# The first loads reordered and the statistics' pieces redistributed in a fused group norm and depthwise convolution kernel

## The chip, the core and the metric

The kernel runs on one core of a Trainium2 chip. The metric is the device time of one execution in microseconds (us). Engines are called as in the profile: PE (TensorE matmuls), PEld (TensorE weight loads), DVE (VectorE), ACT (ScalarE), POOL (GpSimd), SP (the queue that issues nearly all DMAs).

## The reference

```python
# x: (32, 384, 56, 56) float32
g = x.reshape(32, 32, 12, 56, 56)                 # 32 groups of 12 channels
m, s = g.mean((2, 3, 4)), g.var((2, 3, 4))
v = ((g - m) / sqrt(s + 1e-5)).reshape(x.shape)   # group norm, no affine
out = x + dwconv(v, w77) + dwconv(v, w53) + dwconv(v, w35)
out += dwconv(dwconv(v, w7w), w7h) + dwconv(dwconv(v, w5w), w5h) + (b77 + b53 + b35)
```

All the convolutions are depthwise with zero padding, so the kernel folds them into one 7x7 kernel and one bias per channel.

## The kernel before, in words

An image's 56 rows are cut into four quarters of 14; the 128 partitions hold 32 images x 4 quarters. A channel is then 128 x 784 values, with three halo rows (168 values) above and below in `xin`. The 32 groups of 12 channels are worked off in order, each in three chunks of four channels; `xin` is a ring of three groups. A step is one channel n = 12 g + i of group g.

In step n, PE first transposes the normalised tiles of channel n+2 (nine tiles, L809, and a rest tile, L806), then convolves channel n as matmuls with the banded weights: half 0 (L838 high part, eight matmuls; then L849 low part, four) and half 1 (L838 ten, L842, L849). Half 0 writes a PSUM bank that DVE must first have emptied of channel n-1 (`first_done`, L700); the low parts need DVE's `low` (L693), which takes what ACT's `high` (L570) left over.

DVE's step n: `first_half(n)` (L700), `low(n+2)` (L693), then some pieces of the statistics of the next groups (L665, 21 pieces per group, each 112 values of four channels). In one step of each group it also runs `aggregate` (L670 and L673, the tile `spread`); two steps later PE multiplies `spread` by a 0/1 matrix (L857, in the middle of half 0), and DVE takes the result (L677, L682, L684). ACT takes a root (L557), DVE the reciprocal (L688), POOL scales (`scale_and_shift`, L496 to L506), and POOL then fills the halo rows outside the image (`pads`, L460) before the next group's first channel can be normalised (ACT L563, POOL L468 `normalise_last`; POOL L478 to L489 make the rest tile). POOL also adds half 1 to x (L539, needs `first_done` and ACT's `y`, L576).

How many pieces DVE takes in each step is written out: `upto` is the running total per step, `LATE` = 2 is the step after which `aggregate` comes, and `late` (1 in group 0, else 0) shifts that whole chain. From group 1 on, 16 pieces of the group after next are taken ahead in every group.

Before the steps: ACT and SP load ten small weight arrays; SP loads x by groups and chunks, four DMAs per chunk, halo rows included (`load`, L348); DVE takes group 0's first seven pieces, makes the 7x7 kernels (L712 to L740), then the other 14 pieces. SP saves the expanded weights to DRAM (`save`, L353 to L366) after group 0's loads and, once these have landed, loads them back as bands (L305, L321, L326), a band between two chunks of x of group 1. Convolving channel 0 needs band 0.

Lines that the change and the prediction's steps touch: the constants from L74 on, `small` (L295), SP's first loop (L369 to L384), `pads` (L456), the steps of POOL (L524), ACT (L617), DVE (L709 to L788) and PE (L870 on).

Of the kernel before, what the change touches and what calls it, by code (L numbers as in the profile page):

```python
# [5 lines left out]
def bass_groupnorm_dwconv_kernel(nc: bass.Bass, x, w77, b77, w53, b53, w35, b35, w7w, w7h, w5w, w5h, out):  # L6
# [6 lines left out]
    B, C, H, W = x.shape  # L13
    P = 128
    GROUPS = 32
    CG = C // GROUPS
# [56 lines left out]

    SAVES_AT = NCH  # L74
    BANDS_AT = {NCH + 1: 0, NCH + 2: 1, NCH + 3: 2}
    N_AWAKE = 20

    N_SMALL = 8
    N_EARLY = 16

# [8 lines left out]
    PAD_STEPS = {6: (0, 0), 7: (0, 1), 9: (1, 0), 10: (1, 1)}  # L89
# [14 lines left out]
    with ctx:  # L104
# [3 lines left out]
        def sem(name):  # L108
            return ctx.enter_context(nc.semaphore(name))
# [81 lines left out]
        x_stored = [sem(f"x_stored{k}") for k in range(NCH)]  # L191
        band_loaded = [sem(f"band_loaded{k}") for k in range(NCH)]
# [32 lines left out]
        def wait(eng, semaphore, value):  # L225

            if value > 0:
                eng.wait_ge(semaphore, value)

# [57 lines left out]
        def wait_pads(eng, g, k):  # L287

            eng.wait_ge(pad_ready, (g * NCH + k + 1) * 2 - 1)
            if g == 0 and k == 0:  # L290
# [5 lines left out]
                 (k7w[:, :, :], w7w, 7), (k7h[:, :, :], w7h, 7), (k5w[:, :, :], w5w, 5), (k5h[:, :, :], w5h, 5),  # L296
# [44 lines left out]
        def _(sp):  # L341
# [26 lines left out]

            for e in range(AHEAD):  # L369
                if e == 1:  # L370
                    for dst, src, n in small[N_SMALL:]:
                        load_small(sp, dst, src, n)
                if e == SAVES_AT:
                    save()
                if e in BANDS_AT:
# [6 lines left out]
                    load_rest(sp, 0, k)  # L382
                wait_zeroed(sp, e)
                load(e // NCH, e // NCH, e % NCH)  # L384
# [31 lines left out]
        def _(pool):  # L416
# [39 lines left out]
            def pads(g, k, side):  # L456

                at = (HALO + PIX) * side
                rows = xin[:, g % XRING, k * CHUNK:(k + 1) * CHUNK, at:at + HALO]
# [64 lines left out]
            def steps(g):  # L524
                late = 1 if g == 0 else 0
                for i in range(CG):
# [18 lines left out]
                    if not last_group(g) and i in PAD_STEPS:  # L545
                        pads(g + 1, *PAD_STEPS[i])
# [7 lines left out]
        def _(act):  # L554
# [62 lines left out]
            def steps(g):  # L617
                late = 1 if g == 0 else 0
# [19 lines left out]
        def _(dve):  # L638
# [70 lines left out]
            for s in range(PER):  # L709
                statistics(0, s)  # L710
# [32 lines left out]
            for s in range(PER, NSTAT):  # L743
                last = statistics(0, s)
# [8 lines left out]
            for s in range(PER):  # L753
                statistics(1, s)
            low(0, 0)
            low(0, 1)
            dve.wait_ge(chan_loaded, 16)

            def steps(g):
                first = g == 0  # L760
                late = 1 if first else 0
                more = [g + d < GROUPS for d in range(3)]
                if first:
                    pieces = [(1, s) for s in range(PER, NSTAT)] + [(2, s) for s in range(N_EARLY)]
                    a, b = NSTAT - PER, LATE + late + 1
# [147 lines left out]
```

## Time and profile before

| | before |
|---|---|
| median of 3 runs | 1203.99 us (1203.77 to 1204.8) |
| the profiled execution | 1204.61 us, span 1202.8 us |
| PE busy | 1161.1 us (97%) |
| DVE busy | 1132.9 us (94%) |
| ACT, POOL busy | 1036.9 us (86%), 1044.3 us (87%) |
| DMA | 398.95 MB, mean 332 GB/s |

The busy share is an average over the start, the first groups and 30 alike groups, so it has to be read by stretch. The chain of waits says which engine's work the end hangs on; the timeline of one engine gives start, duration, line and operation of each instruction, with the idle time before it and what ended it in brackets.

### The profile page before, as it was taken

Reading aid. Unit: us, or ns where it says so; the run is one execution under the profiler, and the core shown is the slowest. Engines: PE = TensorE matmul, PEld = TensorE weight load, DVE = VectorE, ACT = ScalarE, POOL = GpSimd, SP = SyncE. Lnnn points to the kernel's source line nnn. Section 1 sums busy time; section 2 is a strip of 40 time slices with the busy share of each in tenths; the row PEclk is TensorE's granted clock in tenths of the full one; section 3 lists DMA queues with packets and bytes.
Section 4 is the critical chain, followed back from the end, with each engine's and each line's share of the span. In section 5 each row is a group of like instructions: output and inputs, shape, how many; then the busy total and the mean of one; then the engine's idle time right before and its main releaser. Section 6 shows DMA issues by size and latency. Waiting matters only on the chain.

```text
span 1202.8 us, 37853 instructions
## 1 busy us (share of the span) xinstructions
PE 1161.1 (97%) x14676; PEld 1158.5 (96%) x14676; DVE 1132.9 (94%) x1724; ACT 1036.9 (86%) x1195; POOL 1044.3 (87%) x1464
## 2 busy tenths in 40 slices
PE   0799999999999999999999999999999999999998
PEld 0699999999999999999999999999999999999998
DVE  6799999999999999999999999999999999999965
ACT  2678888888888888888888888888888888888886
POOL 5678888989888989888989888989888989888985
PEclk9999999999999999999999999999999999999999
DMA  8999999999999999999999999999999999999554
GB/s 304 332 362 344 342 349 339 346 339 346 333 352 348 349 341 342 343 350 340 351 337 345 328 354 350 345 338 353 338 353 337 349 341 345 340 347 343 213 193 164
DMA packets 139365, 398.95 MB, mean 332 GB/s; under 512 B 19274, under 2 KB 31019, under 8 KB 139188
## 3 DMA queue, kind: packets, MB, share of 16 engines
q1 hardware_dynamic: 138148, 395.98, 90.3%
q8 instruction: 117, 1.92, 0.6%
q10 hardware_dynamic: 1040, 0.56, 0.2%
q14 instruction: 60, 0.49, 0.1%
HBM read 240.71 MB, written 155.77 MB: 330 GB/s over the span
## 4 chain that ended last, share of the span: by engine, by line
PE 92%; DVE 3%; DMA 2%; SPq 1%; issue 0%; ACT 0%; POOL 0%; ACTq 0%; POOLq 0%
PE cps L838 39%; PE tps L809 30%; PE cps L849 20%; DMA xin<-in_x_dram 2%; PE tps L806 2%; PE cps L842 2%; DVE bns L665 1%; DVE xL L693 1%; SPq L348 1%; DMA bias_strip<-bstrip 0%; PE cps L857 0%; DVE xin L700 0%; SPq L305 0%; ACT xT L570 0%; POOL rstrip L451 0%
## 5 line engine op out<-in xcount | busy, mean ns | idle before, releaser
L838 PE MATMUL cps<-band,xT 122*128 122x168 f16 (+1 forms) x6912 | 610.5, 233 | 6.5 <-DVE xin L700 3.5
L693 DVE TENSOR_TENSOR xL<-tps,xT 120x1152 f16<-120x1152 f32 x384 | 519.5, 1353 | 25.9 <-ACT xT L570 11.9
L539 POOL TENSOR_TENSOR xin<-xin,y 128x490 f32<-128x490 f32 x383 | 437.7, 1143 | 101.1 <-ACT y L576 89.4
L838 PEld LDWEIGHTS cps<-band,xT 122*128 122x128 f16 x6912 | 502.0, 97 | 8.2 <-issue 4.3
L570 ACT ACTIVATE xT<-tps 120x1280 f16<-120x1280 f32 x384 | 469.8, 1223 | 4.5 <-PE tps L806 4.5
L809 PE MATMUL tps<-ident,z 128*120 128x128 f32 x3456 | 441.2, 273 | 1.3 <-ACT z L563 1.3
L665 DVE BATCH_NORM_STATS2 bns<-xin 128x6 f32<-128x448 f32 x672 | 386.1, 612 | 11.2 <-DMA xin<-in_x_dram 11.2
L563 ACT ACTIVATE z<-xin,norm 128x720 f32<-128x720 f32 x384 | 376.9, 982 | 0.6 <-POOL xin L460 0.4
L809 PEld LDWEIGHTS tps<-ident,z 128*120 128x120 f32 x3456 | 371.4, 138 | 1.5 <-ACT z L563 1.5
L576 ACT ACTIVATE y<-cps,chan 128x490 f32<-128x490 f32 x383 | 256.8, 671 | 129.9 <-PE cps L849 129.9
L849 PE MATMUL cps<-band,xL 122*128 122x168 f16 (+1 forms) x3456 | 367.3, 232 | 1.2 <-DVE xL L693 1.2
L849 PEld LDWEIGHTS cps<-band,xL 122*128 122x128 f16 x3456 | 259.1, 98 | 1.4 <-DVE xL L693 1.4
L468 POOL TENSOR_SCALAR z<-xin,norm 128x360 f32<-128x360 f32 x384 | 247.1, 644 | 8.4 <-PE tps L806 2.2
L700 DVE SCALAR_TENSOR_TENSOR xin<-cps,chan,xin 128x378 f32<-128x378 f32 x384 | 229.1, 597 | 20.7 <-PE cps L849 17.3
L460 POOL TENSOR_SCALAR xin<-xin,inside,norm 128x672 f32<-128x672 f32 x191 | 172.6, 904 | 0.2
L806 PE MATMUL tps<-ident,zr 128*120 128x128 f16 x384 | 84.2, 219 | 0.2 <-POOL zr L489 0.2
L842 PE MATMUL cps<-rband,xT 120*128 120x112 f16 x384 | 81.9, 213 | 0.0
L478 POOL TENSOR_SCALAR zf<-xin,norm 128x160 f32<-128x160 f32 x96 | 60.7, 632 | 0.0
L483 POOL CAST zr<-zf 128x320 f16<-128x320 f32 x96 | 43.2, 450 | 12.6
L489 POOL TENSOR_TENSOR zr<-zf,zr 128x160 f16<-128x160 f32 x96 | 47.0, 489 | 8.2
L806 PEld LDWEIGHTS tps<-ident,zr 128*120 128x120 f16 x384 | 51.2, 133 | 0.4 <-POOL zr L489 0.4
L857 PE MATMUL cps<-spread,same 128*128 128x12 f32 x64 | 10.7, 240 | 28.3 <-DVE spread L673 28.3
(72 smaller groups left out, 199.0 us busy)
## 6 DMA issues: line engine op xcount, KB each, us to landing
out_dram<-xin SPq DMA_DIRECT2D x383, 392.0 KB, 4.0
xin<-in_x_dram SPq DMA_DIRECT2D x192, 560.0 KB, 6.3
xin<-in_x_dram SPq DMA_DIRECT2D x192, 476.0 KB, 6.9
band<-taps_strip SPq DMA_DIRECT2D x96, 252.0 KB
rband<-rest_strip SPq DMA_DIRECT2D x96, 105.0 KB
band<-taps_strip SPq DMA_DIRECT2D x186, 4.5 KB
band<-bias_strip SPq DMA_DIRECT2D x96, 5.2 KB
rest_strip<-rstrip SPq DMA_DIRECT2D x1, 720.0 KB
```

The source lines that it names most:

```text
L460: nc.gpsimd.tensor_scalar(rows, rows, inside[:, side:side + 1], norm[:, g % XRING, 2 + side:3 + side], ALU.mult, ALU.add).then_inc(pad_rea ...
L468: nc.gpsimd.tensor_scalar(z_tiles(n, NT_ACT, NT), x_tiles(g % XRING, i, NT_ACT, NT), norm[:, g % XRING, 0:1], norm[:, g % XRING, 1:2], ALU ...
L539: nc.gpsimd.tensor_tensor(xs, xs, y[:, i % 2, :].rearrange("p (r w) -> p r w", w=WIDTHS[1]), ALU.add).then_inc(sum_done, 1)
L563: nc.scalar.activation(z_tiles(n, 0, NT_ACT), x_tiles(g % XRING, i, 0, NT_ACT), ACT.Identity, bias=norm[:, g % XRING, 1:2], scale=norm[:, ...
L570: nc.scalar.activation(xT[0:KP, i % 3, :], tps[0:KP, i % 2, 0:(NT + 1) * P], ACT.Copy).then_inc(hi_ready, 1)
L576: nc.scalar.activation(y[:, i % 2, :].rearrange("p (r w) -> p r w", w=WIDTHS[1]), c_half(1), ACT.Identity, scale=chan[:, n:n + 1]).then_in ...
L665: return nc.vector.bn_stats(bns[:, s, :], xin[:, g % XRING, k * CHUNK:(k + 1) * CHUNK, at:at + STAT])
L693: nc.vector.tensor_tensor(xL[0:KP, i % 3, :], tps[0:KP, i % 2, 0:NT * P], xT[0:KP, i % 3, 0:NT * P], ALU.subtract).then_inc(lo_ready, 1)
L700: nc.vector.scalar_tensor_tensor(out=xs, in0=c_half(0), scalar=chan[:, n:n + 1], in1=xs, op0=ALU.mult, op1=ALU.add).then_inc(first_done, 1)
L809: nc.tensor.transpose(tps[0:KP, i % 2, t * P:(t + 1) * P], z[:, i % 2, t * KP:(t + 1) * KP], ident[:, :])
L838: nc.tensor.matmul(dst[:, :, col:col + cols], xT[0:KB, i % 3, t * P:(t + 1) * P], mats[part][:, :, off:off + cols], start=(t, part) == (sp ...
L849: last = nc.tensor.matmul(dst[:, :, col:col + cols], xL[0:KB, i % 3, t * P:(t + 1) * P], mats[0][:, :, off:off + cols], start=False, stop= ...
```

## The change

It does four things. (1) At the start ACT loads five of the small arrays instead of eight, and SP the other five ahead of its first x load; DVE makes the 7x7 kernels before any piece of group 0's statistics. (2) For group 1, SP loads only the 14 own rows of each quarter (`load_inner`); the halo rows come later in 18 DMAs of their own (`load_halos`), and POOL's `pads` of group 1 waits for them. (3) `late` is 2, 2, 1 in groups 0, 1, 2. The chain of group 0 runs `aggregate` after step 5 and the matrix product in step 6; with `late` 2 both halo fills of the first chunk stand in step 7, right behind the scaling. (4) Groups 2, 3, 4 get 7, 12, 14 pieces taken ahead instead of 16; `upto` of group 0 is a list, and that of all other groups comes from a formula, which gives 1, 3, 5, 6, 8, 10, 12, 13, 15, 17, 19, 21 from group 4 on.

```diff
+    LATES = (2, 2, 1)
+    EARLIES = (7, 12, 14)
+    UPTO_FIRST = (0, 2, 4, 7, 11, 14, 14, 15, 16, 17, 19, 21)
...
+    HALOS_AT = {2 * NCH: 0, 2 * NCH + 1: 1}
...
-    N_SMALL = 8
+    N_SMALL = 5
+    N_FIRST = 4
...
-    PAD_STEPS = {6: (0, 0), 7: (0, 1), 9: (1, 0), 10: (1, 1)}
+    PAD_STEPS = {6: [(0, 0)], 7: [(0, 1)], 9: [(1, 0)], 10: [(1, 1)]}
+    PAD_STEPS_FIRST = {7: [(0, 0), (0, 1)], 9: [(1, 0)], 10: [(1, 1)]}
...
+        def lateness(g):
+            return LATES[g] if g < len(LATES) else 0
+        def n_early(g):
+            return EARLIES[g] if g < len(EARLIES) else N_EARLY
...
-                 (k7w[:, :, :], w7w, 7), (k7h[:, :, :], w7h, 7), (k5w[:, :, :], w5w, 5), (k5h[:, :, :], w5h, 5),
+                 (k5w[:, :, :], w5w, 5), (k5h[:, :, :], w5h, 5), (k7w[:, :, :], w7w, 7), (k7h[:, :, :], w7h, 7),
...
+            for dst, src, n in small[N_SMALL:]:
+                load_small(sp, dst, src, n)
+            def load_inner(g, k):
+                for q in range(Q):
+                    src = bass.AP(x.tensor, (g * CG + k * CHUNK) * H * W + q * PIX, [[C * H * W, B], [H * W, CHUNK], [1, PIX]])
+                    sp.dma_start(xin[q::Q, g, k * CHUNK:(k + 1) * CHUNK, HALO:HALO + PIX], src).then_inc(x_loaded[g][k], 16)
+            def load_halos(g, k):
+                for q in range(Q):
+                    for edge, at, there in ((q * PIX - HALO, 0, q > 0), ((q + 1) * PIX, HALO + PIX, q < Q - 1)):
+                        if there:
+                            src = bass.AP(x.tensor, (g * CG + k * CHUNK) * H * W + edge, [[C * H * W, B], [H * W, CHUNK], [1, HALO]])
+                            sp.dma_start(xin[q::Q, g, k * CHUNK:(k + 1) * CHUNK, at:at + HALO], src).then_inc(halo_loaded[k], 16)
             for e in range(AHEAD):
-                if e == 1:
-                    for dst, src, n in small[N_SMALL:]:
-                        load_small(sp, dst, src, n)
...
+                if e in HALOS_AT:
+                    load_halos(1, HALOS_AT[e])
                 wait_zeroed(sp, e)
-                load(e // NCH, e // NCH, e % NCH)
+                if e // NCH == 1:
+                    load_inner(1, e % NCH)
+                else:
+                    load(e // NCH, e // NCH, e % NCH)
+            load_halos(1, NCH - 1)
...
             def pads(g, k, side):
                 at = (HALO + PIX) * side
+                if g == 1:
+                    pool.wait_ge(halo_loaded[k], 2 * (Q - 1) * 16)
...
-                late = 1 if g == 0 else 0
+                late = lateness(g)
...
-                    if not last_group(g) and i in PAD_STEPS:
-                        pads(g + 1, *PAD_STEPS[i])
+                    if not last_group(g):
+                        for k, side in (PAD_STEPS if late < 2 else PAD_STEPS_FIRST).get(i, []):
+                            pads(g + 1, k, side)
...
-            for s in range(PER):
-                statistics(0, s)
             dve.wait_ge(weights_loaded, 160)
...
             dve.wait_ge(sums_ready, 2)
-            for s in range(PER, NSTAT):
+            for s in range(NSTAT):
                 last = statistics(0, s)
...
-            for s in range(PER):
+            for s in range(N_FIRST):
                 statistics(1, s)
             low(0, 0)
+            for s in range(N_FIRST, PER):
+                statistics(1, s)
             low(0, 1)
...
-                if first:
-                    pieces = [(1, s) for s in range(PER, NSTAT)] + [(2, s) for s in range(N_EARLY)]
-                    a, b = NSTAT - PER, LATE + late + 1
-                    upto = [a * (i + 1) // b if i < b else a + N_EARLY * max(0, i - 5) // (CG - 6) for i in range(CG)]
-                else:
-                    pieces = [(1, s) for s in range(N_EARLY, NSTAT)] + [(2, s) for s in range(N_EARLY)]
-                    upto = [2, 4, 5, 7, 8, 9, 11, 13, 15, 17, 19, 21]
+                taken = n_early(g - 1) if g else PER
+                pieces = [(1, s) for s in range(taken, NSTAT)] + [(2, s) for s in range(n_early(g))]
+                end = LATE + late + (1 if g == 0 else 0)
+                a, b = NSTAT - taken, end + 1
+                upto = [a * (i + 1) // b if i < b else a + n_early(g) * (i + 1 - b) // (CG - b) for i in range(CG)]
+                if g == 0:
+                    upto = UPTO_FIRST
...
-                    if more[1] and i - late == LATE:
+                    if more[1] and i == end:
                         last.then_inc(stat_step, 1)
                         aggregate(g + 1)
```

## Rows read from the trace of the kernel before

**Rows 1.** By stretch: start:end, us; busy of PE, PEld, DVE, ACT, POOL; granted clock, DMA, GB/s.

```profile
62.00:64.00 2.00, 2.00 (x19) 2.00 (x17) 1.97 (x6) 0.36 (x1) 0.46 (x1) 0.57 1.05 305
400.00:800.00 400.00, 400.00 (x5087) 400.00 (x5085) 389.56 (x589) 357.34 (x412) 356.95 (x501) 1.00 0.94 344
```

**Rows 2.** Timeline of PE (start, duration, line): first matmuls of channels 0 and 7.

```profile
37.77 0.73 PE L838 MATMUL cps<-band,xT 122*128 122x140 f16 x8 [1.31 <-DMA rband<-rest_strip]
68.55 0.72 PE L838 MATMUL cps<-band,xT 122*128 122x140 f16 x8
```

**Rows 3.** Timeline of DVE: last statistics of group 0, two waits in group 0's steps.

```profile
19.72 7.45 DVE L665 BATCH_NORM_STATS2 bns<-xin 128x6 f32<-128x448 f32 x14
43.62 1.36 DVE L693 TENSOR_TENSOR xL<-tps,xT 120x1152 f16<-120x1152 f32 x1 [2.18 <-ACT xT L570]
53.55 1.68 DVE L665 BATCH_NORM_STATS2 bns<-xin 128x6 f32<-128x448 f32 x3 [1.33 <-DMA xin<-in_x_dram]
```

**Rows 4.** Timeline of SP and ACT at the start: x loads, small loads, channel 0's `high`.

```profile
1.65 2.73 SPq L348 DMA_DIRECT2D xin<-in_x_dram  x4
4.43 1.09 SPq L300 DMA_DIRECT2D bia<-in_L_conv_b_dram  x2
35.45 1.24 ACT L570 ACTIVATE xT<-tps 120x1280 f16<-120x1280 f32 x1 [0.86 <-PE tps L806]
```

**Rows 5.** Issue to landing of group 0's last two x DMAs (issued from 10.1 to 10.8).

```profile
DMA to landing us min/median/max: 10.5/10.7/10.9
```

**Rows 6.** Timeline of DVE, step 2 of a steady group and step 3.

```profile
236.28 1.36 DVE L693 TENSOR_TENSOR xL<-tps,xT 120x1152 f16<-120x1152 f32 x1
237.56 0.62 DVE L665 BATCH_NORM_STATS2 bns<-xin 128x6 f32<-128x448 f32 x1
238.22 0.72 DVE L670 BATCH_NORM_AGGREGATE triple<-bns 128x2 f32<-128x126 f32 x1
...
238.97 0.47 DVE L673 TENSOR_TENSOR spread<-quarter,triple 128x12 f32<-128x12 f32 x1
239.37 0.60 DVE L700 SCALAR_TENSOR_TENSOR xin<-cps,chan,xin 128x378 f32<-128x378 f32 x1
...
241.15 1.14 DVE L665 BATCH_NORM_STATS2 bns<-xin 128x6 f32<-128x448 f32 x2
```

**Rows 7.** Timeline of POOL and PE beside rows 6.

```profile
238.52 0.90 POOL L460 TENSOR_SCALAR xin<-xin,inside,norm 128x672 f32<-128x672 f32 x1
239.41 0.64 POOL L468 TENSOR_SCALAR z<-xin,norm 128x360 f32<-128x360 f32 x1
240.39 0.72 PE L838 MATMUL cps<-band,xT 122*128 122x140 f16 x8
```

**Rows 8.** The same DVE operations in step 3 of group 0, and POOL's next instruction.

```profile
59.92 0.17 DVE L673 TENSOR_TENSOR spread<-quarter,triple 128x12 f32<-128x12 f32 x1
60.01 0.60 DVE L700 SCALAR_TENSOR_TENSOR xin<-cps,chan,xin 128x378 f32<-128x378 f32 x1
60.69 1.15 POOL L539 TENSOR_TENSOR xin<-xin,y 128x490 f32<-128x490 f32 x1 [1.34 <-DVE xin L700]
```

**Rows 9.** Another meeting of POOL and DVE, at the start (timelines of both).

```profile
19.15 1.80 POOL L451 COPY rstrip<-strip 96x196 f16<-96x196 f16 x6 [5.69 <-DVE strip L736]
19.18 0.34 DVE L739 CAST bhi<-bia 96x4 f16<-96x4 f32 x1
```

**Rows 10.** PE waits for DVE's first half: DVE's instruction, then PE's.

```profile
55.15 0.59 DVE L700 SCALAR_TENSOR_TENSOR xin<-cps,chan,xin 128x378 f32<-128x378 f32 x1
55.89 0.72 PE L838 MATMUL cps<-band,xT 122*128 122x140 f16 x8 [1.64 <-DVE xin L700]
```

**Rows 11.** From scaling to rest tile in group 0: POOL, then PE's rest transpose.

```profile
69.64 0.19 POOL L496 TENSOR_TENSOR tmp<-tmp 128x1 f32<-128x1 f32 x1
76.79 0.49 POOL L489 TENSOR_TENSOR zr<-zf,zr 128x160 f16<-128x160 f32 x1
77.45 0.22 PE L806 MATMUL tps<-ident,zr 128*120 128x128 f16 x1
```

More of the change, by code:

```diff
@@ L191, in bass_groupnorm_dwconv_kernel @@
         x_stored = [sem(f"x_stored{k}") for k in range(NCH)]
+        halo_loaded = [sem(f"halo_loaded{k}") for k in range(NCH)]
         band_loaded = [sem(f"band_loaded{k}") for k in range(NCH)]
@@ L617, in steps @@
             def steps(g):
-                late = 1 if g == 0 else 0
+                late = lateness(g)
                 for i in range(CG):
@@ L759, in steps @@
             def steps(g):
-                first = g == 0
-                late = 1 if first else 0
+                late = lateness(g)
                 more = [g + d < GROUPS for d in range(3)]
-                if first:
-                    pieces = [(1, s) for s in range(PER, NSTAT)] + [(2, s) for s in range(N_EARLY)]
-                    a, b = NSTAT - PER, LATE + late + 1
-                    upto = [a * (i + 1) // b if i < b else a + N_EARLY * max(0, i - 5) // (CG - 6) for i in range(CG)]
-                else:
-                    pieces = [(1, s) for s in range(N_EARLY, NSTAT)] + [(2, s) for s in range(N_EARLY)]
-                    upto = [2, 4, 5, 7, 8, 9, 11, 13, 15, 17, 19, 21]
+                taken = n_early(g - 1) if g else PER
[5 more added lines that the diff above has]
+                    upto = UPTO_FIRST
                 for i in range(CG):
@@ L870, in steps @@
             def steps(g):
-                late = 1 if g == 0 else 0
+                late = lateness(g)
                 for i in range(CG):
```

## The prediction

> **What bounds the kernel now.** I read the page first (PE busy 97%, DVE 94%), then the table of busy time by stretch, then the timelines of single engines. The table splits the run in two. From about 100 us to the tail PE is busy in every microsecond, 400 of 400, while DVE has 389.6 [rows 1]. A step has 38 matmuls, and two more per group for `spread`, so 5087 are 133.3 steps: 3.00 us each, 2.99 without the product. Here nothing can be gained by moving work, and a wait that PE does not have today is paid in full. The other part is the ramp: PE starts channel 0 at 37.77 and channel 7 at 68.55 [rows 2], 30.8 us for seven steps that would take 21.1 at the steady rate (7 x 2.99 + 0.17 for the product with `spread`). These 9.7 us, and what comes before 37.77, are what the change can win.
>
> In steps I use these costs of DVE: first half plus `low` 1.78 (from 239.37 to 241.15), `low` alone 1.28 (236.28 to 237.56), a further piece 0.52 (two take 1.14, one 0.62) [rows 6] to 0.53 (14 in 7.45) [rows 3]. A step with two pieces is then 2.83, with three 3.36: over PE's 2.99. The end of a first half releases PE's matmul 0.15 later (55.15 + 0.59 to 55.89) [rows 10].
>
> **The start.** Five small loads now stand ahead of x on SP. At 0.55 each (1.09 for two) [rows 4] that is 2.75 us; since SP issued nothing before 1.65, part of it may fall into that time, and x starts 1.1 to 2.75 later. Group 0's last x DMA lands at about 21.6 (10.75 + 10.9) [rows 5]. Its delay lies between nothing (the small rows crossed the same DMA engines before) and 2.75; I take 1.3, near the lower issue bound, because SP most likely starts as soon as it can. DVE makes the 7x7 kernels while x is in flight, some 5.3 us of small instructions that stood between the first 7 pieces and the other 14, so after the last landing only 7 pieces are left: 22.9 + 7 x 0.53 + 0.1 = 26.7, against 27.2 now (19.72 + 7.45) [rows 3]. Channel 0's `high`, which ended at 36.7 [rows 4], ends at 36.3. The save's DMAs follow x on the same queue, so the earlier kernels do not bring the bands forward by as much; band 0, which ends PE's wait at 37.77 [rows 2], gains about 1.3 us from 0.5 MB of halo rows taken out ahead of it and loses about as much to the later x. I let PE start between 36.5 and 37.7; the next paragraph shows why this does not matter.
>
> **Steps 0 to 6 of group 0.** PE's first long wait becomes the product in step 6, right behind `aggregate` in step 5 (before, a whole step lay between). So the time is DVE's work from the end of channel 0's `high` to `spread`: 6 first halves with `low`, 10.7; two more `low`, 2.6; 3 + 14 pieces at 0.53, 9.0; `aggregate` 0.04 + 0.72 + 0.03 + 0.17 = 0.96, when POOL is idle as in [rows 8]. That is 23.2. To it come waits for ACT's `high`: before, 2.2 in step 0 [rows 3]; with fewer pieces in steps 0 and 1 I put 0.7 in each, 1.4 (bounds 0 and 2.2). The DMA wait of 1.33 for group 1's last chunk [rows 3] goes: a quarter fewer bytes are ahead of it, and its pieces come a step later. `spread` is ready at 36.3 + 23.2 + 1.4 = 60.9. PE alone, from 36.5, could stand there at 58.2, or at 59.4 from 37.7; so DVE decides and PE waits some 2.7 us (1.5 if it starts late). Then 0.1 for the release, 0.17 for the product and what is left of the step, 2.99 less about 0.56 for the eight high matmuls: channel 7 at 63.6 instead of 68.55. **Gain 4.9** (bounds 2.5 with late landings, 7 if DVE's waits vanish).
>
> Before, PE's granted clock was 0.57 from 62 to 64 [rows 1], about half of that stretch at the lower of the two levels (1.2 instead of 2.4 GHz), after four waits in 14 us; the transposes in it took some 1 us too long. The new wait of 2.7 us may do the same. Not in the sum; it would cost 1 to 1.3.
>
> **Halo fills later, groups 0 and 1.** With `late` 2 scaling comes one step later than in group 0 before (+2.99), and the second fill follows at once instead of after one L468 (0.64 [rows 7]) and one L539 (1.15 [rows 8]), some 1.7 with their overlap. Before, the rest tile was ready at 77.28 (76.79 + 0.49) and PE took it at 77.45 [rows 11]: 0.17 in hand. So PE waits 2.99 - 1.7 - 0.17 = 1.1, in group 0 and again in group 1, whose chain had two steps more before. **Loss 2.2** (0.4 either way). The wait for the halo rows itself costs nothing if they land before about 69, and they are issued around 45; POOL's next sum and L468 would queue behind it.
>
> **Pieces moved into groups 1 to 3.** In steady state DVE's first half may come 1.03 us later before PE waits: with two pieces it would end 236.28 + 2.33 + 0.60 + 0.15 = 239.36, against 240.39 [rows 6, 7]. Group 1 has four steps of three pieces and `aggregate` in the last: 4 x 0.53 + 0.96 - 3 x 0.15 (each step's idle) - 1.03 = 1.6. Before, groups 0 and 1 lost 0.8 around there to three-piece steps; those go. Groups 2 and 3 have three pieces in the step with `aggregate`: some 0.65 and 0.45. **Loss 1.9 net** (0.8 to 3).
>
> **Groups 4 to 30: one piece more ahead of `aggregate`.** This is the largest term. Both lists reach 5 after step 2, but step 2 itself held one piece and now holds two. In the trace `low` starts at 236.28, held there by ACT's `high`, so a lighter step 0 does not bring it forward. One piece, L670, `spread` asked for at 238.97, first half 239.37 to 239.97 [rows 6]; PE starts its matmul at 240.39 [rows 7], so 240.12 is early by 0.27. With one more piece `spread` is asked for at 239.49.
>
> What then happens hangs on POOL. `spread` took 0.47 and ended as POOL's L460 did (238.52 + 0.90 = 239.42) [rows 6, 7]; with POOL idle from 59.35 to 60.69 it took 0.17, and the first half came 0.09 behind its start [rows 8]. The two do not run side by side. At 239.49 POOL's next instruction, L468, has been running since 239.41 and ends at 240.05 [rows 7]. If DVE waits for it, the first half runs from 240.00 (0.05 ahead of the end, as now) to 240.60 and PE starts at 240.75: **0.36 late**. If DVE slips in, the first half starts at 239.58, PE could start at 240.33, and nothing is lost. So the bounds are 0 and 0.36 in each of 27 groups, 0 and 9.7 us. I take 0.36: at the start a CAST of four columns, 0.03 behind the first of six POOL copies, took 0.34, about one copy (1.80 / 6) [rows 9], so a lead of 0.03 was enough for POOL; here it has 0.08.
>
> The Trainium skill (SBUF — State Buffer, Who interferes with whom) says that a DVE instruction with two SBUF inputs contends with a GpSimd instruction that reads SBUF, and that whoever issues first holds the shared ports to its end. By that rule `spread`, a product of two SBUF tiles, is blocked until 240.05, as in my sum; without such a lock the whole kernel would come out near its old time. The rows agree for `spread` arriving in mid-instruction; none shows it arriving 0.08 behind the start.
>
> PE never makes this up, since it has no other idle time there. Steps 4 and 5 also get a piece more, but step 3 gets one fewer, and there the first halves still end 0.3 or more ahead of PE's need.
>
> **Sum.** 1204.61 (the profiled execution; span 1202.8) - 4.9 + 2.2 + 1.9 + 9.7 = 1213.5. The median of the runs is 0.6 below the profiled execution, so I forecast **1212.9**, slower.
>
> **Rivals.**
> 1. *DVE gets ahead of POOL, or the phase slips by 0.1.* The ramp's small net gain is all that is left: 1204.0 - 4.9 + 4.1 = 1203.2, not slower. The point is where `spread` is asked for: before 239.41 on the scale of rows 7 it is free. Against it: the same phase in every group that I looked at, and rows 9. Chance 0.20.
> 2. *The ramp wins more than I give it* (x not delayed, DVE's waits gone, the halo chain hidden by slack that I don't see) together with rival 1: some 4 us better, 1199. For it: all of its parts cut waits that the trace shows. Against it: DVE is the limit there, not x. Chance 0.07.
> 3. *The start gets worse on top of the forecast*: x late by the full 2.75, PE at the lower clock after step 6, and 18 DMAs of 672-byte rows slowing the queue by a us or two: 2.75 - 1.3 + 1.2 + 1.5 = some 4 more, 1217. Chance 0.10.
> 4. *The change doesn't do what it says*: DVE does not get the small weights before x lands, so the kernels still stand between pieces and the last 14 pieces wait: the gain of 4.9 shrinks by up to 5; with the 9.7 that is 1218. The weights are at the queue's head now, so 0.03.
>
> **How the numbers follow.** The forecast has the remaining 0.60; its own range is 1209.5 to 1216.5. The range for 8 in 10 has to take in most of rival 1: 1202 to 1217.5. About 0.2% (2.4 us) is what a measurement here can tell from no change. Faster by that: rival 2 and a fifth of rival 1, 0.10. Within: most of rival 1, 0.15. Slower: 0.75.
>
> **What would show it.** Right: in steady groups PE has an idle time of about 0.36 before the first matmul of channel 4, ended by DVE's L700, once per group, and L673 takes 0.5 to 0.6. PE's channel 7 starts near 63.6 after a wait in L857 of some 2.7; PE waits about 1.1 at the rest tile in step 10 of groups 0 and 1. Wrong: PE busy in all of 400 to 800, or channel 7 later than 66.

## The result, and the profile after

The changed kernel takes 1212.27 us (median of 4 runs, 1210.94 to 1212.65), against 1203.88 for the kernel before in the same comparison (4 runs, 1202.23 to 1204.8): a ratio of 1.007, 95% interval 1.0059 to 1.0082. It is slower by 8.4 us. The profiled execution took 1212.38 with a span of 1210.6, 7.8 more than before's 1202.8. Each run below has its ratio to the kernel before as measured beside it, where that kernel's median was between 1203.38 and 1205.06; each profile and each count of groups is that of one execution.

In the changed kernel the lines of before have moved: the product with `spread` is L898 (before L857), the high matmuls L879 (L838), transposes L850 and L847 (L809, L806), first half L741 (L700), `low` L734 (L693), pieces L706 (L665), `aggregate` L711 and L714 (L670, L673), POOL's halo fill L500 (L460) and `normalise_last` L508 (L468), its sum L579 (L539).

The page of the changed kernel, busy time by engine and the chain that ended last by engine:

```profile
PE 1166.5 (96%) x14676; PEld 1160.0 (96%) x14676; DVE 1131.5 (93%) x1724; ACT 1036.9 (86%) x1195; POOL 1043.8 (86%) x1464
...
PE 80%; DVE 10%; ACT 4%; issue 3%; POOL 1%; DMA 1%; ACTq 0%; SPq 0%; POOLq 0%; DVEq 0%
```

DVE has 10% of the chain now, against 3% before, since PE now waits for it again and again. Busy time by stretch says where (columns as in [rows 1]; PEclk is the granted clock, 1.00 being 2.4 GHz and 0.50 being 1.2 GHz):

```profile
core 0: us, PE busy (x) PEld busy (x) DVE busy (x) ACT busy (x) POOL busy (x), PEclk, DMA share, GB/s
...
57.00:60.50 3.50, 0.60 (x8) 0.40 (x6) 3.42 (x7) 1.01 (x1) 1.57 (x2) 0.81 1.00 337
60.50:62.00 1.50, 1.39 (x10) 1.39 (x11) 0.26 (x3) 0.00 (x0) 0.00 (x0) 0.50 0.95 383
62.00:64.00 2.00, 2.00 (x17) 2.00 (x15) 1.97 (x5) 0.08 (x1) 0.00 (x0) 0.50 1.02 368
64.00:66.00 2.00, 2.00 (x13) 2.00 (x12) 0.07 (x1) 1.52 (x3) 1.15 (x1) 0.50 0.81 241
66.00:68.00 2.00, 2.00 (x30) 2.00 (x28) 1.11 (x3) 1.28 (x3) 0.64 (x1) 1.00 0.89 318
...
400.00:800.00 400.00, 398.42 (x5050) 396.95 (x5048) 385.00 (x584) 354.65 (x408) 353.92 (x496) 1.00 0.94 342
```

Between 400 and 800 PE is no longer busy all the time; in step 6 it has 2.9 us of nothing, and then works at 1.2 GHz until about 66. The clock fell while PE was idle: a mean of 0.81 over the 3.50 us from 57.00 means that the last 1.3 us of them, from about 59.2, were at 0.50. PE's timeline (start, duration, operation; in brackets the idle time before it and what ended it) shows the waits of the ramp, to be held against [rows 2]:

```profile
56.89 0.72 PE L879 MATMUL cps<-band,xT 122*128 122x140 f16 x8 [0.54 <-DVE xin L741]
60.61 0.60 PE L898 MATMUL cps<-spread,same 128*128 128x12 f32 x2 [3.01 <-DVE spread L714]
...
63.68 2.12 PE L850 MATMUL tps<-ident,z 128*120 128x128 f32 x9
...
65.70 0.87 PE L879 MATMUL cps<-band,xT 122*128 122x140 f16 x8
...
74.39 1.20 PE L850 MATMUL tps<-ident,z 128*120 128x128 f32 x9 [0.45 <-ACT z L604]
75.87 0.27 PE L847 MATMUL tps<-ident,zr 128*120 128x128 f16 x1 [0.28 <-POOL zr L529]
75.97 0.72 PE L879 MATMUL cps<-band,xT 122*128 122x140 f16 x8
...
101.47 0.72 PE L879 MATMUL cps<-band,xT 122*128 122x140 f16 x8 [1.19 <-DVE xin L741]
```

Channel 7 starts at 65.70 instead of 68.55. A step's transposes take 2.12 at the low clock instead of 1.15. Channel 10, the first whose tiles need the late halo fills, starts 4.15 after channel 9 (71.82) instead of 2.99; so does channel 22 in group 1 (4.16). PE waits there first for ACT's z (0.45), which POOL's second halo fill holds up, and then for the rest tile (0.28). Channel 18, the end of group 1's three-piece steps, waits 1.19.

In steady groups two things happen. Timelines of DVE, POOL and PE, first of a group around 458 us, then of the next group:

```profile
458.25 0.17 DVE L714 TENSOR_TENSOR spread<-quarter,triple 128x12 f32<-128x12 f32 x1
458.35 0.60 DVE L741 SCALAR_TENSOR_TENSOR xin<-cps,chan,xin 128x378 f32<-128x378 f32 x1
...
458.15 0.64 POOL L508 TENSOR_SCALAR z<-xin,norm 128x360 f32<-128x360 f32 x1
...
459.14 0.72 PE L879 MATMUL cps<-band,xT 122*128 122x140 f16 x8
```

```profile
494.29 0.57 DVE L714 TENSOR_TENSOR spread<-quarter,triple 128x12 f32<-128x12 f32 x1
494.78 0.60 DVE L741 SCALAR_TENSOR_TENSOR xin<-cps,chan,xin 128x378 f32<-128x378 f32 x1
...
494.19 0.65 POOL L508 TENSOR_SCALAR z<-xin,norm 128x360 f32<-128x360 f32 x1
...
495.53 0.72 PE L879 MATMUL cps<-band,xT 122*128 122x140 f16 x8 [0.18 <-DVE xin L741]
```

Both times `spread` starts 0.10 behind POOL's L508. In the first group it takes 0.17 and PE loses nothing; in the second it lasts until L508 ends, and PE's step is late. (The recorded idle time of PE is only 0.18; what the meeting costs is read from the length of the groups.) Of groups 4 to 30, 8 are of the free kind (one lasts 36.04 us) and 19 of the blocked kind (36.37). 19 x 0.33 to 0.34 is 6.4 us, most of the 7.8.

### The profile page after: what moved, and what is told of

It reads as the page before. It is cut to its first block, busy times and chain, and to the rows that moved or that the text cites. A ratio compares the mean times of both kernels' runs of the same rounds, so it can differ in the third digit from the quotient of the medians.

```text
span 1210.6 us, 37872 instructions
## 1 busy us (share of the span) xinstructions
PE 1166.5 (96%) x14676; PEld 1160.0 (96%) x14676; DVE 1131.5 (93%) x1724; ACT 1036.9 (86%) x1195; POOL 1043.8 (86%) x1464
## 4 chain that ended last, share of the span: by engine, by line
PE 80%; DVE 10%; ACT 4%; issue 3%; POOL 1%; DMA 1%; ACTq 0%; SPq 0%; POOLq 0%; DVEq 0%
PE cps L879 35%; PE tps L850 25%; PE cps L890 17%; DVE xL L734 3%; DVE bns L706 3%; ACT xT L611 2%; PE tps L847 1%; PE cps L883 1%; DVE xin L741 1%; DVE triple L711 1%; DMA xin<-in_x_dram 1%; ACT z L604 1%; PE cps L898 0%; POOL xin L500 0%; DVE strip L774 0%
## 5 line engine op out<-in xcount | busy, mean ns | idle before, releaser
L879 PE MATMUL cps<-band,xT 122*128 122x168 f16 (+1 forms) x6912 | 611.0, 233 | 6.3 <-DVE xin L741 5.8
L734 DVE TENSOR_TENSOR xL<-tps,xT 120x1152 f16<-120x1152 f32 x384 | 519.7, 1353 | 29.5 <-ACT xT L611 21.2
L579 POOL TENSOR_TENSOR xin<-xin,y 128x490 f32<-128x490 f32 x383 | 437.5, 1142 | 111.5 <-ACT y L617 91.8
L879 PEld LDWEIGHTS cps<-band,xT 122*128 122x128 f16 x6912 | 502.1, 97 | 10.6 <-issue 9.8
L850 PE MATMUL tps<-ident,z 128*120 128x128 f32 x3456 | 441.4, 273 | 1.9 <-ACT z L604 1.5
L706 DVE BATCH_NORM_STATS2 bns<-xin 128x6 f32<-128x448 f32 x672 | 386.9, 615 | 2.9 <-DMA xin<-in_x_dram 2.8
L850 PEld LDWEIGHTS tps<-ident,z 128*120 128x120 f32 x3456 | 371.3, 138 | 2.7 <-ACT z L604 2.3
L741 DVE SCALAR_TENSOR_TENSOR xin<-cps,chan,xin 128x378 f32<-128x378 f32 x384 | 230.4, 600 | 33.1 <-PE cps L890 32.9
L508 POOL TENSOR_SCALAR z<-xin,norm 128x360 f32<-128x360 f32 x384 | 246.8, 643 | 6.8 <-PE tps L847 0.8
L500 POOL TENSOR_SCALAR xin<-xin,inside,norm 128x672 f32<-128x672 f32 x191 | 172.3, 903 | 0.4
L847 PE MATMUL tps<-ident,zr 128*120 128x128 f16 x384 | 84.3, 220 | 0.8 <-POOL zr L529 0.8
L847 PEld LDWEIGHTS tps<-ident,zr 128*120 128x120 f16 x384 | 51.1, 133 | 1.5 <-POOL zr L529 1.5
L898 PE MATMUL cps<-spread,same 128*128 128x12 f32 x64 | 10.9, 245 | 30.2 <-DVE spread L714 30.2
```

The lines of the kernel that those rows point to most:

```text
L500: nc.gpsimd.tensor_scalar(rows, rows, inside[:, side:side + 1], norm[:, g % XRING, 2 + side:3 + side], ALU.mult, ALU.add).then_inc(pad_rea ...
L508: nc.gpsimd.tensor_scalar(z_tiles(n, NT_ACT, NT), x_tiles(g % XRING, i, NT_ACT, NT), norm[:, g % XRING, 0:1], norm[:, g % XRING, 1:2], ALU ...
L579: nc.gpsimd.tensor_tensor(xs, xs, y[:, i % 2, :].rearrange("p (r w) -> p r w", w=WIDTHS[1]), ALU.add).then_inc(sum_done, 1)
L706: return nc.vector.bn_stats(bns[:, s, :], xin[:, g % XRING, k * CHUNK:(k + 1) * CHUNK, at:at + STAT])
L734: nc.vector.tensor_tensor(xL[0:KP, i % 3, :], tps[0:KP, i % 2, 0:NT * P], xT[0:KP, i % 3, 0:NT * P], ALU.subtract).then_inc(lo_ready, 1)
L741: nc.vector.scalar_tensor_tensor(out=xs, in0=c_half(0), scalar=chan[:, n:n + 1], in1=xs, op0=ALU.mult, op1=ALU.add).then_inc(first_done, 1)
```

## Experiments

Each is a kernel on the chip. "Groups" below are the 27 steady ones, 4 to 30. The diffs leave out the line that makes the tile `pause`, and those of kernels built on e2 leave out e2's own line.

### Is it the order of the pieces? (three runs)

The theory is that one more piece ahead of `aggregate` brings `spread` to just behind the start of POOL's `normalise_last`, and that this costs the steady groups. The rival puts the loss in the ramp or in the new loads.

**e1_old_split**: the changed kernel with the old order of pieces in steady groups.

```diff
                 if g == 0:
                     upto = UPTO_FIRST
+                elif g > len(EARLIES):
+                    upto = [2, 4, 5, 7, 8, 9, 11, 13, 15, 17, 19, 21]
```

> The changed kernel with the running totals of before (2, 4, 5, 7, ...) in groups 4 to 30, so one piece instead of two in the step that aggregates; everything else as changed. Theory (the second piece pushes the request for spread behind the start of POOL's L468, DVE waits, PE waits 0.33): the changed trace shows this in 19 of the 27 groups, 19 x 0.335 = 6.4 us go, about 1206, and spread takes 0.47 in every one of these groups, ending with POOL's fill. Rival (the loss lies in the first groups, where the chain was moved): no change, 1212. What is left over 1203.9 is the net of everything else in the change, some 2 us by the two traces.

Measured: 1206.21 us (10 runs), ratio 1.002 (1.001 to 1.0029), span 1204.5. Of `spread` in the whole run (x32: shortest, middle, longest in ns; then first and last start):

```profile
L714 DVE TENSOR_TENSOR spread<-quarter,triple x32: 170/466/474, 26.8 to 1141.7; 128x12 f32<-128x12 f32 x32
```

All steady groups are back to the 0.47 of before [rows 6] and to 36.04 us. The rest of the change without the new order costs 2.7 us.

**e2_fill_moved**: the changed kernel, new order kept, but POOL's last halo fill one step later, so that L508 stands earlier and POOL is idle when `spread` comes.

```diff
-    PAD_STEPS_LAST = {1: (2, 0), 2: (2, 1)}
+    PAD_STEPS_LAST = {1: (2, 0), 3: (2, 1)}
```

> The changed kernel with POOL's last halo fill one step later (step 3 instead of 2), so that POOL is done with its normalising when DVE asks for spread; DVE's work is untouched. Theory (POOL's running instruction blocks DVE's product of two SBUF tiles): spread takes 0.17 in groups 4 to 30, no wait of PE there, about 1206. Rival (a piece more simply makes DVE's step too long, 0.52 against 0.27 in hand): PE still waits, 1212 or more, since POOL has no part in it.

Measured: 1205.31 us (10 runs), ratio 1.0011 (1.0002 to 1.0021), span 1203.3. The same row:

```profile
L714 DVE TENSOR_TENSOR spread<-quarter,triple x32: 170/171/172, 27.1 to 1141.0; 128x12 f32<-128x12 f32 x32
```

No group is blocked, and each lasts 36.04. DVE's extra piece alone is thus free, as the sum had it (early by 0.27 without the meeting); the meeting with POOL is the whole price of the steady groups.

**e3_new_split_alone**: the kernel before with nothing but the new order of pieces from group 1 on.

```diff
-                    upto = [2, 4, 5, 7, 8, 9, 11, 13, 15, 17, 19, 21]
+                    upto = [1, 3, 5, 6, 8, 10, 12, 13, 15, 17, 19, 21]
```

> The kernel before with the new running totals (1, 3, 5, 6, 8, ...) in groups 1 to 31 as its only edit. Theory: the race for the ports is lost in most of the 30 groups with an aggregate; at the changed kernel's 19 of 27 that is 21 x 0.335 = 7 us, about 1211 (1204 if every group wins, 1214 if every group loses). Rival (the split costs nothing by itself, it needs the later chain of the first groups): 1204.

Measured: 1210.28 us (4 runs), ratio 1.005 (1.0035 to 1.0065), span 1208.6.

```profile
L673 DVE TENSOR_TENSOR spread<-quarter,triple x32: 171/557/574, 27.3 to 1146.0; 128x12 f32<-128x12 f32 x32
```

18 of the 29 groups from 131 us on are blocked, 5.8 us more in span. The new order does it alone, and again it wins some of the time.

### When does DVE lose? (four runs)

**e4_later_request**: the changed kernel with two one-column memsets between `aggregate` and `spread`.

```diff
+                for k in range(2):
+                    nc.vector.memset(pause[k][:, :], 0.0)
                 dve.wait_ge(triple_ready, g + 1)
                 nc.vector.tensor_tensor(spread[:, :, :], ...)
```

> The changed kernel with two memsets of one column on DVE between the aggregate and spread, which push the request for spread back by some 0.05 to 0.1 us. Theory (whoever comes first; DVE is some 0.1 behind POOL's start and wins in 8 groups of 27 by a hair): with the later request DVE loses in all 27, 8 x 0.335 = 2.7 us more, 1215. Rival (which groups lose is decided by something else than the order of the two requests): still a mixture, 1212, or spread out by under 1 us of added work.

Measured: 1212.68 us (4 runs), span 1211.6; 25 of 27 blocked. The edit failed as a delay: the memsets run almost wholly while `aggregate` still does, and `spread` starts 0.09 to 0.10 behind L508 as without them. So 25 blocked groups stand against 19 at nearly the same recorded start, and the median is no different from the changed kernel's (1212.27): neither theory is settled by it.

**e9_request_inside**: one memset of 128x256 values in that place.

```diff
+                nc.vector.memset(pause[:, :], 0.0)
                 dve.wait_ge(triple_ready, g + 1)
```

> The changed kernel with one memset of 128x256 values, on a tile of its own, between aggregate and spread on DVE. By the memset of 128x1344 values in 1.18 us (the start of the trace) it should take some 0.2 us, so that spread is asked for about 0.3 us behind the start of POOL's L508 instead of 0.1. Theory (the one that has started holds the other up; 0.1 behind is too close to call, 0.3 is not): spread is blocked in all 27 groups 4 to 30, takes some 0.35 instead of 0.57 because POOL's instruction ends at the same time, DVE's first half follows that end as before, and each group lasts 36.37. Against 19 blocked groups that is 8 x 0.33 = 2.6 more, 1214.9, and some 1.0 more for the groups that are not steady would be the most beyond it. Rival (which groups are blocked has nothing to do with when spread is asked for): about 19 of 27 again; the free ones then lose the 0.2 in DVE's own time, but the first half has 0.16 in hand by the free groups of the changed kernel, so 1212 to 1213. A second rival (DVE gets in between at any time within POOL's instruction): none blocked, 1206 to 1207.

Measured: 1208.56 us (6 runs; before 1205.06 there), ratio 1.0031 (1.0019 to 1.0044), span 1205.5. DVE and POOL in one group:

```profile
457.03 0.27 DVE L713 MEMSET pause<- 128x256 f32 x1
457.22 0.11 DVE L716 TENSOR_TENSOR spread<-quarter,triple 128x12 f32<-128x12 f32 x1
...
456.97 0.64 POOL L509 TENSOR_SCALAR z<-xin,norm 128x360 f32<-128x360 f32 x1
```

The opposite of what the theory expected: `spread` starts 0.25 behind POOL and is free in 23 groups. Three readings were left: an instruction in between lets `spread` get ready under its cover, and so ask earlier than its record says; coming later is better; or there is something about a memset.

**e10_reduce_between** (a sum instead of the memset) and **e11_aggregate_later** (the memset ahead of `aggregate`, so that `spread` stands right behind it again, but later) tell these apart.

```diff
+                nc.vector.tensor_reduce(pause[:, 0:4], ident[:, :].rearrange("p (a b) -> p a b", a=4), AX.X, ALU.add)
                 dve.wait_ge(triple_ready, g + 1)
```

> As the kernel with one memset between aggregate and spread, but the instruction in between is a sum over a 128x128 tile (0.28 us at the start of the trace, one SBUF input and no memset). If an instruction that runs between the two lets spread get ready behind it, so that it asks earlier than its own record says, 20 or more of the 27 groups 4 to 30 are free again (spread 0.11, groups 36.07), about 1208.5. If the memset alone did that, 20 or more are blocked (spread up to 0.41, groups 36.37), about 1214.

Measured: 1209.28 us (4 runs; before 1204.22), span 1206.8; 7 of 27 blocked, 20 free. `spread` starts 0.12 to 0.14 behind L508 there. So it is not something that only a memset does.

```diff
+                nc.vector.memset(pause[:, :], 0.0)
                 nc.vector.memset(pace[:, :], 0.0)
                 nc.vector.bn_aggr(triple[:, 1:3], ...)
```

> The changed kernel with the same memset of 128x256 values (0.27 us) AHEAD of aggregate, so that aggregate and spread stand next to each other as in the changed kernel and spread is asked for some 0.3 us behind the start of POOL's L508 instead of 0.1. Phase theory (0.1 behind the start is a toss, 0.3 behind is lost): all 27 blocked, spread some 0.35, ending with POOL's instruction, groups of 36.37: 1214.9. Rival (the later spread comes, the freer it is, as 23 of 27 free groups at 0.25 behind with the memset in between would say): 20 or more free, groups of about 36.1: 1208 to 1209.

Measured: 1215.82 us (4 runs), ratio 1.0098 (1.0081 to 1.0115), span 1214.9. All 27 groups are blocked, each as here:

```profile
461.49 0.29 DVE L716 TENSOR_TENSOR spread<-quarter,triple 128x12 f32<-128x12 f32 x1
461.70 0.60 DVE L743 SCALAR_TENSOR_TENSOR xin<-cps,chan,xin 128x378 f32<-128x378 f32 x1
...
461.12 0.65 POOL L509 TENSOR_SCALAR z<-xin,norm 128x360 f32<-128x360 f32 x1
...
462.45 0.72 PE L881 MATMUL cps<-band,xT 122*128 122x140 f16 x8 [0.18 <-DVE xin L743]
```

At 0.37 behind, with nothing in between, DVE always loses; `spread` ends as POOL's instruction does, and PE's wait is the same 0.18 on record. The span is 4.3 over the changed kernel's: 8 more blocked groups are 2.7, and group 3's `spread` already starts 1.6 later (170.63 against 169.00). So with `spread` right behind `aggregate` the phase decides: 0.37 behind always loses, 0.10 behind goes either way, and with POOL idle (e2) it never loses. Why one group wins and the next loses at the same recorded lead stays open. With an instruction in between that outlasts `aggregate` by 0.14 to 0.27 (e10, e9) the recorded phase does not decide, since 0.25 behind mostly wins; that such an instruction lets DVE ask earlier is argued, not shown.

### What the ramp is worth (three runs on top of e2)

**e5_pe_awake**: e2, and PE transposes the identity 13 times into an unused bank while it waits in step 6.

```diff
                     if h == 0 and share:
+                        if g == 0:
+                            pe.wait_ge(lo_ready, n + 2)
+                            for t in range(13):
+                                nc.tensor.transpose(tps[:, (i + 1) % 2, 0:P], ident[:, :], ident[:, :])
                         share_triples(g + 1, False)
```

> e2_fill_moved with 13 transposes of the identity on PE in step 6 of group 0, in the time in which PE waits for spread (they write a PSUM buffer that nobody needs then). In the changed kernel PE stood idle from 57.6 to 60.6 and its granted clock was 0.50 from 60.5 to 65.5; channel 7 came 5.1 us after the product with spread began, where 2.6 would be the steady rate. Theory (the idle time brings the lower level): with PE busy the clock stays at 1.00, channel 7 comes 2.0 to 2.5 earlier, 1205.3 - 2.3 = 1203. Rival (the lower clock has another cause, or DVE's wait for half 0 hides it): 1205.

Measured: 1203.74 us (11 runs; before 1203.38), ratio 0.9999 (0.999 to 1.0008), span 1201.9. PE's timeline in e2, then in e5:

```profile
60.68 0.39 PE L898 MATMUL cps<-spread,same 128*128 128x12 f32 x2 [3.01 <-DVE spread L714]
...
64.45 1.27 PE L879 MATMUL cps<-band,xT 122*128 122x140 f16 x8
...
67.99 0.72 PE L879 MATMUL cps<-band,xT 122*128 122x140 f16 x8
```

```profile
58.32 1.64 PE L889 MATMUL tps<-ident 128*128 128x128 f32 x13 [0.46 <-DVE xL L734]
60.87 0.39 PE L901 MATMUL cps<-spread,same 128*128 128x12 f32 x2 [0.91 <-DVE spread L714]
...
63.54 0.72 PE L879 MATMUL cps<-band,xT 122*128 122x140 f16 x8
...
66.53 0.72 PE L879 MATMUL cps<-band,xT 122*128 122x140 f16 x8
```

With PE at work the granted clock stays at 1.00, and from the product to channel 7 it takes 2.67 us, not the 3.77 of e2 or the 5.09 of the changed kernel. In e2 channel 7 itself still runs partly at the low clock; counted to channel 8 it is 5.66 in e5, 7.31 in e2 and 8.23 in the changed kernel (68.84 - 60.61), so the low clock cost 1.65 and 2.6. The medians of e5 and e2 differ by the same 1.6 (2.3 were expected, from the changed kernel's deeper fall).

The milder fall in e2 is not e2's doing. The wait before the product is 3.0 to 3.3 in e1, e2, e4, e9, e10 and e11 alike, and from the product to channel 8 e4 and e9 take 7.3 as e2 does (the granted clock is 0.50 from 62.2 to 65.6 in e2, from 60.7 to 64.2 in e4), e1, e10 and e11 8.3 to 8.7 (from 59.3 to 66.2 in e10, and 59.2 to 66.0 in the changed kernel). The same wait costs either 1.6 or 2.6 to 3, so kernels with that wait, compared by one profile each, can differ by 1 us in the ramp for no reason in their edits.

**e6_halos_with_x**: e2 with group 1's halo rows loaded with x as before.

```diff
-                if e in HALOS_AT:
-                    load_halos(1, HALOS_AT[e])
...
-                if e // NCH == 1:
-                    load_inner(1, e % NCH)
-                else:
-                    load(e // NCH, e // NCH, e % NCH)
-            load_halos(1, NCH - 1)
+                load(e // NCH, e // NCH, e % NCH)
```

(and POOL's wait for the halo rows of group 1 taken out)

> e2_fill_moved with group 1's x loaded with its halo rows in one go, as before the change (no load_inner, no load_halos, no wait for halo rows). Theory (what the split buys is that group 1's first chunk lands 0.5 MB earlier, for which DVE waited until 33.7 at the start): DVE's first pieces of group 1 start some 1.3 later, channel 0's low with them, 1 to 1.3 us more, 1206.5; the later chunks land well before their pieces in either order. Rival (the wait for x in the middle of group 0, 1.33 before the change, comes back as well): 1207.5 or more. Other rival (nothing, the start is bound elsewhere): 1205.3.

Measured: 1208.58 us (5 runs), ratio 1.0043 (1.0029 to 1.0057), 3.3 over e2.

```profile
38.61 0.75 PE L869 MATMUL cps<-band,xT 122*128 122x140 f16 x8 [2.87 <-DMA rband<-rest_strip]
...
64.17 0.60 PE L888 MATMUL cps<-spread,same 128*128 128x12 f32 x2 [3.01 <-DVE spread L704]
69.25 1.04 PE L869 MATMUL cps<-band,xT 122*128 122x140 f16 x8
```

Band 0 comes 1.9 later than in e2 (PE starts at 38.61 against 36.70), the product 3.5 later. To have the halo rows out of the way is worth more than expected. DVE's first pieces of group 1 wait for x too (until 35.00, against 33.40 in e2), and the clock falls twice: to a mean of 0.53 from 39.00 to 42.50, behind PE's wait for the band, and again behind the product, as deep as in the changed kernel (5.08 us from the product to channel 7). Of the 3.5, 1.2 are there when DVE starts its first half of channel 0 (41.23 against 40.02), and 2.3 more come in its next wait for ACT's `high` (2.89 against 0.60), in the first stretch of low clock. The rival's wait for x in the middle of group 0 did not come back. How much of the 3.3 is due to each was not separated.

**e7_old_start**: e2 with the old order of small loads, kernels and pieces at the start.

```diff
-    N_SMALL = 5
+    N_SMALL = 8
...
+            for s in range(PER):
+                statistics(0, s)
             dve.wait_ge(weights_loaded, 160)
...
-            for s in range(NSTAT):
+            for s in range(PER, NSTAT):
                 last = statistics(0, s)
```

(and SP's small loads, two again, back behind its first x chunk, in the old order)

> e2_fill_moved with the old order at the start: eight small loads on ACT, two on SP behind the first x chunk, seven pieces of group 0 ahead of the 7x7 kernels. Theory (the statistics of group 0 ended 1.0 earlier in the changed trace, 26.1 against 27.2, and that moves everything behind it): 1 us more, 1206.3. Rival (what counts is when the bands and group 1's first chunk land, and these hang on the DMA queue, which is no longer delayed by the small loads): 1205 or less.

Measured: 1206.99 us (8 runs), ratio 1.0029 (1.0019 to 1.0039), 1.7 over e2 (0.9 in the profiled spans). The product starts at 61.60, 0.92 after e2's, about the 1 us that the theory gave the start. The other 0.8 of the medians no trace shows.

### A version that beats both

**e8_reworked** takes what paid and leaves out what cost: e2 and e5, the old order from group 2 on, a lighter order in group 1 and `late` of 1 there, and in group 0 POOL scales and fills the first chunk before its sum in step 7.

```diff
-    LATES = (2, 2, 1)
-    EARLIES = (7, 12, 14)
+    LATES = (2, 1)
+    EARLIES = (12,)
...
-    UPTO_FIRST = (0, 2, 4, 7, 11, 14, 14, 15, 16, 17, 19, 21)
+    UPTO_FIRST = (0, 2, 4, 7, 11, 14, 16, 18, 20, 22, 24, 26)
...
+                    if late == 2 and i == 7:
+                        pool.wait_ge(recip_ready, g + 2)
+                        scale_and_shift(g + 1)
+                        pool.wait_ge(norm_ready, g + 2)
+                        for k, side in PAD_STEPS_FIRST[7]:
+                            pads(g + 1, k, side)
...
+                elif g == 1:
+                    upto = [3, 5, 7, 9, 11, 13, 15, 17, 19, 21, 23, 25]
+                else:
+                    upto = [2, 4, 5, 7, 8, 9, 11, 13, 15, 17, 19, 21]
```

> e2_fill_moved, e5's transposes, and the waits of the first groups taken out: late is 2, 1, 0; group 2 gets 12 pieces ahead and all later groups 16, at most two in a step with few exceptions; the running totals of before from group 2 on; POOL scales and fills the halo rows of group 1 ahead of its sum of step 7 instead of behind it. Theory: of the changed kernel's waits go 1.2 (rest tile, group 0), 1.6 and 1.2 (group 1), 0.8 (groups 2 and 3), 4.8 in all, and e5's 2.3: 1205.3 - 4.8 - 2.3 = 1198.2, faster than before by 0.4%. Rival (DVE's work that is moved into groups 0 and 1 makes new waits there): 1201 or more.

Measured: 1199.65 us (6 runs, 1199.48 to 1199.89; before 1203.38), ratio 0.9966 (0.9955 to 0.9978), span 1197.7. PE's waits from 55 us to the tail, all of them (us in total, times, longest):

```profile
PE cps L911 <- DVE spread L720: 0.9, 1, 0.9
PE cps L889 <- DVE xin L747: 0.5, 1, 0.5
PE tps L899 <- DVE xL L740: 0.5, 1, 0.5
```

For the changed kernel the same view has 23 waits for the first half alone:

```profile
PE cps L879 <- DVE xin L741: 5.8, 23, 1.2
PE cps L898 <- DVE spread L714: 3.0, 1, 3.0
PE tps L850 <- ACT z L604: 0.9, 2, 0.5
PE tps L847 <- POOL zr L529: 0.6, 2, 0.3
```

The halo waits and the group 1 waits are gone but for 0.3 (channel 10 starts 3.28 after channel 9, channel 22 2.99 after channel 21), and channel 7 starts at 63.20, near the 63.6 that the prediction gave the change itself. In the steady groups `spread` comes 0.45 behind L508 and takes some 0.2, so the meeting is still there but too late in POOL's instruction to make PE wait. What each part of the rework is worth was not separated.

## Why the prediction was right, and where its sum was not

Direction, place and size came out: 1212.27 measured, 1212.9 forecast, and the mechanism (a lost meeting of `spread` with POOL, paid in full because PE has no idle time to give) is what e1, e2, e3 and e11 show. But two terms were mis-sized, one each way: the ramp won 2 us less than forecast and the steady groups lost 3.3 less. That the total came within 0.6 us is in part luck. From the starts of PE's channels in the two traces:

| term | forecast | measured |
|---|---|---|
| start and ramp, to channel 7 | -4.9 | -2.85 (65.70 - 68.55) |
| halo fills, groups 0 and 1 | +2.2 | +2.33 (4.15 - 2.99 and 4.16 - 2.99) |
| pieces in groups 1 to 3, net | +1.9 | +1.9 (1.59 + 0.63 + 0.48, less the 0.8 of before) |
| groups 4 to 30 | +9.7 | +6.4 (19 blocked groups) |
| sum | +8.9 | +7.8, the difference of the spans |

**The start** was near. DVE's 21 pieces end at 26.13 (forecast 26.7, before 27.2 [rows 3]), and PE starts channel 0 at 35.80 (forecast 36.5 to 37.7). It hung on something that was not foreseen: the 7x7 kernels took 10.2 us instead of 5.3, below. It cost nothing, as the last x DMA of group 0 landed only at 22.3, just when DVE had done the 14 pieces of the first two chunks (22.2).

**Steps 0 to 6** were right up to the product: `spread` starts at 60.39 (forecast 60.9) and PE waits 3.01 (2.7). DVE's two waits for `high` are 0.60 and 0.69 (0.7 each).

**The clock is the step that failed.** The text put the low clock behind the new wait outside the sum, at 1 to 1.3, and as a part of the third rival. It came, and cost 2.4: 5.09 us from the product to channel 7 against 2.67 in e5, where PE did not idle. A wait of 3 us in PE had to be priced with what follows it. It left channel 7 at 65.70, just short of the 66 that the prediction named as a sign of being wrong. In e2 the same wait cost 1.1 by channel 7 and 1.65 by channel 8: the granted clock fell later (1.00 until 62) and for a shorter time; as e4 and e9 show, that is not e2's edit, and what makes the difference stays open.

**The halo fills and the pieces of groups 1 to 3** came out as worked out: 1.16 and 1.17 for 1.1 each, 1.59 for 1.6, 0.63 and 0.48 for 0.65 and 0.45. The third rival's price of a us or two for the halo rows' own DMAs is shown by no run; e6, which takes them out, is slower.

**The steady groups**: the price per blocked group was right (0.33 to 0.34 for 0.36), the count was not. The step that failed is the reading of [rows 9], that a lead of 0.03 was enough for POOL, so that 0.08 would be enough every time: that was one meeting, of another DVE operation (a cast). At a recorded 0.10 the winner changes from group to group: 19 of 27 lost, 18 of 29 in e3. Only well inside POOL's instruction, with `spread` right behind `aggregate`, is it certain (27 of 27 in e11). The forecast and the first rival each held for a part of the groups. The end of the term's bounds was taken for its value; the rows of before did not show an outcome at that lead, and something between the bounds would have been the better price.

The Trainium skill (SBUF — State Buffer, Who interferes with whom) has a DVE instruction with two SBUF inputs contend with a GpSimd instruction that reads SBUF, and the first to issue keep the ports. The runs agree where `spread` follows `aggregate` directly and the order is clear: no group blocked with POOL idle (e2), all with POOL 0.37 ahead (e11). Elsewhere the recorded starts do not give the order of issue: the same 0.10 ended both ways, and 0.25 behind (e9) DVE was free in 23 of 27 groups.

## What to carry to other kernels

When a change moves a short instruction of one engine across the start of another's on ports that they share, price the meeting by its phase: look for a place where the other engine is idle, and move the other instruction rather than hope for the draw (e2 won all 27 groups with one number). A new idle time in front of PE can cost the wait and then the low clock behind it (here 3.0 us, and 1.6 to 3 more), and a few throwaway matmuls may pay for themselves (13 transposes here). And an engine that is busy all the time in the steady part turns each 0.3 us of lateness per round into the total, however large the gain at the start looks.

## What the runs showed of the hardware

**Small DVE instructions were held up beside POOL's at the start.** Timelines of DVE and of POOL in the changed kernel:

```profile
7.26 1.24 DVE L762 TENSOR_TENSOR bia<-bia 96x4 f32<-96x4 f32 x1
8.53 1.06 DVE L763 TENSOR_TENSOR bia<-bia 96x4 f32<-96x4 f32 x1
...
10.87 2.84 DVE L774 CAST strip<-kabs 96x196 f16<-96x196 f32 x1
...
6.66 3.37 POOL L476 CAST xT<-ones_at 32x1920 f16<-32x1920 f32 x3
10.09 1.78 POOL L465 MEMSET xin<- 128x2016 f32 x1
11.81 1.78 POOL L466 MEMSET xin<- 128x2016 f32 x1
```

The same instructions took 0.16, 0.16 and 0.26 in the kernel before, where POOL was idle at that time; its cast:

```profile
18.34 0.26 DVE L735 CAST strip<-kabs 96x196 f16<-96x196 f32 x1
```

The two sums of `bia` tiles end at 8.49 and 9.59, each 0.01 behind the end of one of POOL's three casts (8.48 and 9.58). The DVE cast starts while one memset runs and ends at 13.71, 0.12 behind the end of the next (13.59): it had waited first and still let the second memset go ahead. By the Trainium skill (SBUF — State Buffer, Who interferes with whom) a DVE cast can go into a mode that takes the shared port pair and then contends with GpSimd, and a DVE instruction with two SBUF inputs contends with a GpSimd instruction that reads SBUF; both fit, a cast beside memsets and sums of two SBUF tiles beside a cast.

**The clock.** In a wait of 3.01 us (57.60 to 60.61) PE's granted clock fell to 0.50 at about 59.2 and stayed there until about 66, though PE was busy again from 60.61. In e4 the same wait brought 0.50 only from 60.7 to 64.2. With 13 transposes in the gap (e5) it stayed at 1.00.
